# Writing count matrices to memory: one transfer per span, or four

## What was changed

Each span's write of 16 places goes out as four writes of four places, issued one behind the other on the same queue. Each of the four adds 16 to the semaphore, so that the waits on it count in 64 instead of 16.

```diff
 def evict(i, b, n):
     act.wait_ge(counted.sem, counted.after(n + 3))
-    act.wait_ge(kept[b].sem, kept[b].after(16 * i + 16))
+    act.wait_ge(kept[b].sem, kept[b].after(64 * i + 64))
...
     for b in range(2):
-        sp.sem_inc(kept[b].sem, 16)
+        sp.sem_inc(kept[b].sem, 64)
...
         sp.wait_ge(evicted.sem, evicted.after(n + 3))
-        sp.wait_ge(kept[1 - b].sem, kept[1 - b].after(16 * i + 16 * b + 16))
-        sp.dma_start(bk.pairs[:, bass.ds(col, SPAN * P)].rearrange("p (e q) -> p e q", q=P),
-                     AS[:, b, 0:SPAN, :]).then_inc(kept[b].sem, 16)
+        sp.wait_ge(kept[1 - b].sem, kept[1 - b].after(64 * i + 64 * b + 64))
+        to = bk.pairs[:, bass.ds(col, SPAN * P)].rearrange("p (e q) -> p e q", q=P)
+        for q in range(SPAN // GS):
+            sp.dma_start(to[:, q * GS:(q + 1) * GS, :], AS[:, b, q * GS:(q + 1) * GS, :]
+                         ).then_inc(kept[b].sem, 16)
...
     for b in range(2):
-        sp.wait_ge(kept[b].sem, kept[b].after(16 * (bk.SPANS // 2) + 16))
+        sp.wait_ge(kept[b].sem, kept[b].after(64 * (bk.SPANS // 2) + 64))
```

## What the kernel has to compute

```python
def _L1_gnn_ref(x, src, dst):
    ...
    xs = x * norm_in[:, None]
    h = jax.ops.segment_sum(xs[s], d, num_segments=N)
    return h * norm_out[:, None]

def _L2_gnn_ref(embeddings, edge_index):
    ...
    msgs = embeddings[row] * norm[:, None]
    out = jax.ops.segment_sum(msgs, col, num_segments=num_nodes)
    return out
```

## Baseline

| | before |
|---|---|
| time, median of 3 | 5744.9 us (5737.29 to 5744.96) |
| profiled execution, its own time | 5756.4 us |
| its span | 5754.6 us |
| TensorE busy | 3297.5 us (57%) |
| VectorE busy | 4012.6 us (70%) |
| ScalarE busy | 2059.1 us (36%) |
| GpSimd busy | 2483.0 us (43%) |
| writes of count matrices | 88, 1024.0 KB each, 3.8 us from issue to landing (median) |
| first and last of these writes issued | 2186.2 and 2807.4 us |

### One profiled run, no edit

One profiled execution on the slowest core, in us unless ns is written; L12 is line 12 of the kernel. 1 busy time (PEld: TensorE's weight loads), 2 busy tenths in 40 slices (PEclk: granted clock), 3 DMA queues, 4 the chain that ended last, 5 costly groups with the idle time before them and its releaser, 6 DMA issues. The chain is left out here.

```text
span 5754.6 us, 81933 instructions
## 1 busy us (share of the span) xinstructions
PE 3297.5 (57%) x19921; PEld 2749.0 (48%) x19952; DVE 4012.6 (70%) x11837; ACT 2059.1 (36%) x4997; POOL 2483.0 (43%) x2471
## 2 busy tenths in 40 slices
PE   0783555555514843444669456666664466676763
PEld 0332545554513642333569356655663355565652
DVE  5774777777558777777321567887887568778786
ACT  0673444444410002222100035555553034555552
POOL 0003777777710000000000277777770477777760
PEclk6895666666657986777889667777776567778776
DMA  3694555555523633333556266666661366666661
GB/s 104 267 381 156 149 149 149 149 151 147 154 62 87 187 100 134 148 147 147 219 192 242 80 180 199 200 200 200 201 197 47 105 190 200 203 196 203 197 181 41
DMA packets 607849, 955.07 MB, mean 166 GB/s; under 512 B 66136, under 2 KB 403464, under 8 KB 589786
## 3 DMA queue, kind: packets, MB, share of 16 engines
q1 hardware_dynamic: 484338, 625.01, 32.5%
q0 software_dynamic: 118064, 322.86, 20.1%
q10 hardware_dynamic: 5048, 2.49, 0.2%
HBM read 576.77 MB, written 373.33 MB: 165 GB/s over the span
## 5 line engine op out<-in xcount | busy, mean ns | idle before, releaser
L1356 POOL DMA_INDIRECT k_rows<-kv_conv,src_i x1616 | 1625.9, 1006 | 2315.5 <-DVEq L1872 1823.8
L1356 POOL DMA_INDIRECT k_rows<-fused_table,pidx_i x808 | 822.3, 1018 | 283.5 <-issue 170.6
L1903 PE MATMUL pQX<-QX,onehotT 128*128 x3232 | 671.9, 372 | 431.9 <-DVE weight_terms L1769 331.3
L1903 PEld LDWEIGHTS pQX<-QX,onehotT 128*128 128x128 f32 x3232 | 583.3, 267 | 495.2 <-issue 494.4
L1918 PE MATMUL pA<-summands,onehot_sum 128*128 128x136 f32 x3040 | 612.0, 362 | 269.1 <-DVE more_sums L1805 243.4
L1528 PE MATMUL pQX<-QX,onehotT 128*128 x1616 | 447.8, 448 | 464.2 <-DVE rule_scores L1493 449.6
L1968 ACT ACTIVATE away<-iota,dloc 128x128 f32<-128x128 f32 x1616 | 516.0, 390 | 542.7 <-PE pA L1918 534.9
L1918 PEld LDWEIGHTS pA<-summands,onehot_sum 128*128 128x128 f32 x3040 | 533.6, 256 | 326.3 <-issue 180.2
L1768 DVE TENSOR_TENSOR products<-k_rows,pQX 128x512 f32<-128x512 f32 x404 | 275.1, 681 | 494.7 <-DMA k_rows<-kv_conv,src_i 492.9
L1528 PEld LDWEIGHTS pQX<-QX,onehotT 128*128 128x128 f32 x1616 | 372.6, 289 | 486.7 <-issue 486.7
L902 DVE TENSOR_SCALAR onehot_src<-iota_half,bucket_local 128x128 bf16<-128x128 bf16 x1408 | 347.2, 247 | 163.2 <-PE counts_ps L928 157.3
(11 more groups left out here) (481 smaller groups left out, 6337.1 us busy)
## 6 DMA issues: line engine op xcount, KB each, us to landing
second_halves<-k_rows SPq DMA_DIRECT2D x606, 256.0 KB, 3.0
v_rows_back<-second_halves SPq DMA_DIRECT2D x404, 256.0 KB, 4.1
fused_table<-fused_rows SPq DMA_DIRECT2D x200, 512.0 KB, 5.1
pair_matrices<-counts SPq DMA_DIRECT2D x88, 1024.0 KB, 3.8
pair_counts<-pair_matrices SPq DMA_DIRECT2D x50, 1600.0 KB, 6.3
rows<-second_halves SPq DMA_DIRECT2D x202, 256.0 KB, 2.9
k_rows<-kv_conv,src_i POOLq DMA_INDIRECT x1616
k_rows<-fused_table,pidx_i POOLq DMA_INDIRECT x808
```

The source lines that it names most:

```text
L1356: pool.indirect_dma_start(out=slots[:, g, e, :], out_offset=None, in_=table, in_offset=bass.IndirectOffsetOnAxis(ap=indices[:, k:k + 1], a ...
L1903: ins = pe.matmul(pQX[:, e, 0:D + H], OT[:, (n - 1) % 2, e, :], net.QX[:, bass.ds(t, 1), 0:D + H], start=True, stop=True)
```

## A guess before measuring

The prediction took the bound as count, evict (2.05 us), two ordered writes (7.6 us) with the register load crawling beside them, count again. 88 writes at 0.25 us each made it 22 us slower: 5765 us, range 5680 to 5805.

## Measured

Run time went down by 0.8%.

The changed kernel took 5697.1 us (median of four runs, 5691.4 to 5703.2) beside 5744.9 us before (four runs on the same chip): a ratio of 0.992, 95% interval 0.9907 to 0.9933, 48 us faster.

A forecast was written before the change was run, and what follows sets the result against it.

The forecast's parts named there:

- Where the path lies: In the 88-span stage: count, evict (2.05 us), two ordered writes while the register load crawls, count again; VectorE, idle 157.3 us, not limiting.
- the load's end hangs on the landing of the pair's second write: TensorE's long register load (7259 ns) ends when the second write is nearly landed: two ordered writes of 3.8 us, 7.6 us.
- splitting cannot widen a write: In a span's write the 16 DMA engines are already full (0.98 share, 410 GB/s), so four parts move data no faster.
- The cost term: Per span write, shorter packets cost between 0 and 0.58 us, taken as 0.25; 88 writes make 22 us slower.
- The way to the other side: Shorter packets let TensorE's register load fall from 7.26 to about 4 us; kernel near 5605 us; faster had 0.32.
- The chances: For the whole kernel's time against before: faster 0.32, within 0.2% 0.23, slower 0.45.

## Looking back

### Why the prediction was wrong

The main cause, outright: the four writes of a span are issued over 1.55 us instead of as one, and a 17-word register load that TensorE makes while they are in flight gets through in 5.99 us instead of 7.18 us. That is 1.19 us in each of 43 pairs of spans, 51 us, and the kernel became 48 us faster (5744.9 to 5697.1 us). With the same two writes a span issued 1.35 us apart instead of 0.52 us, the load fell from 7.02 to 6.07 us and the kernel was 46 us faster than before instead of 7 us. With the load left out of 87 of the 88 spans, the kernel took 5582.1 us with one write a span and 5581.3 us with four: without the load VectorE sets the pace, and the change is worth nothing.

The prediction was 5765 us, 20 us slower than before. The measured time lies inside its range, 5680 to 5805 us, but on the other side of the kernel before.

- **Where the path lies: right.** The prediction put the limit on the register load and the writes in flight, and not on VectorE. The runs without the load bear that out: VectorE's waits for a count, 157.3 us before, vanish, and the stage falls from 14.3 us to VectorE's own 10.4 us a pair. The writes stayed ordered there, so by themselves they did not hold it above that.
- **The step that failed: that the load's end hangs on the landing of the pair's second write.** The prediction took 7.6 us of two ordered writes as the length of the load, and so counted only what the change does to the writes. That end was a coincidence of length. Read load by load from the trace of the kernel before, the load ends anywhere from 1.7 us ahead of that landing to 0.2 us behind it, 0.6 us ahead on average; in the changed kernel it ends 2.2 us ahead. With four writes of every fourth partition a span landed later (4.3 us after its first issue instead of 3.8), and the load still ended sooner, after 5.27 us, and the kernel took 5670.7 us. The load has a length of its own, and that depends on how the write is handed to the queue.
- **That splitting cannot widen a write: right, and beside the point.** The prediction saw the DMA engines full already. They did stay full during data (412 GB/s after, 410 before) and the span did land no sooner. The prediction stopped there, since it looked at the writer alone and not at what the load gains in that time.
- **The cost term: right in sign, too large.** It charged 0.25 us a write, 22 us in all. In the trace the time from a span's first issue to SyncE's wait passing rose from 3.81 to 3.94 us (medians), 0.13 us. No such loss shows in the pair, which fell by 1.18 us where the load fell by 1.19 us.
- **The way to the other side: right in outcome, wrong in mechanism and in size.** The prediction's strongest rival was a gain by shorter packets, with the load at 4 us and the kernel at 5605 us. Shorter packets alone did next to nothing: two writes with 2 KB packets took 5742.1 us and two with 4 KB packets 5741.9 us, both 0.9988 of before. Long packets were no hindrance: four writes with 8 KB packets, spread over the partitions, gave 0.9864. Time between issues was enough: two writes issued 1.35 us apart instead of 0.52 us took 5705.5 us, 0.9915 of before. And the load fell by 1.2 us, not by 3.2.
- **The chances.** 45% for slower and 32% for faster rested on the tie of the load to the landing, which no row had tested; the rows showed one long load beside one pair of writes.

What stays open: why a load is slow beside a write, and why less so when the same write is issued over a longer time. The runs show both; they do not show where in the chip a word waits. Time between issues is not all: with four writes of 32 neighbouring partitions, issued over 1.58 us, a span took 5.9 us to land, the load 8.43 us and the kernel 5807.2 us. Nor was it tried how much of the long load is due to ScalarE's copies, which run beside it (see the last section).

### What to carry to other kernels

An "issue" gap on an engine's sequencer can be a register load: look up its duration by line, compare the quiet ones (1.36 us here) with those beside transfers (7.18 us), and leave them out to see what they are worth (here 167 us, three and a half times the gain of the change). A large transfer that is issued in parts, with time between them, can shorten a register load beside it even where it lands no sooner itself; so price a change to a transfer also by what runs beside it. To make such loads where no transfer is in flight is the next thing to try; no run here did.

### What the runs showed of the hardware that was not expected

A load of 17 words took 1.36 us in the quiet, 80 ns a word, and 7.18 us beside the writes of the kernel before, 0.42 us a word on average. The Trainium skill ("Runtime: NRT & Kernel Launch", section "Instruction fetch mechanics") gives about 200 ns for a register, as a round trip, and speaks there of the register loads that the runtime puts into a program; the table of this load lies in SBUF. Neither number of this case is that: the quiet one is less than half of it, the one beside the writes twice as much.

The first long load of the kernel before was slow before any write of count matrices was under way. Line 915 in that stretch:

```profile
L915 PEldq TENSOR_LOAD <-span_table_row x1: 4972/4972/4972, 2183.5 to 2183.5; - x1
```

The timeline of ScalarE and of SyncE's queue there:

```profile
2183.95 2.05 ACT L941 COPY counts<-counts_ps 128x512 f32<-128x512 f32 x4 [18.91 <-PE counts_ps L928]
...
2186.19 0.37 SPq L958 DMA_DIRECT2D pair_matrices<-counts  x1
```

From 2183.5 to the first issue at 2186.19 it had 2.7 us, twice what a quiet load needs, and was not done; what ran beside it was the 2.05 us of ScalarE's copies (and VectorE's one-hots, which also run beside quiet loads). In the seven other runs that keep the loads, this first one took 4.2 to 6.0 us. This points to the copies as a second brake, but no run took them away.

A write of 32 neighbouring partitions is slow: quarters of that kind landed 3.6 us after their issue (median), quarters of every fourth partition, with the same bytes and packets, after 2.3 us.
